# Centred rows and deferred 1/sigma for the two feed-forward layers, with GpSimd's early work in another order

## The chip, the cores and the metric

The kernel runs on one core of a Trainium2 chip, in one launch. The metric is the device time in microseconds (us) of an execution. TensorE multiplies matrices, VectorE (DVE), ScalarE (ACT) and GpSimd (POOL) work on rows, SyncE (SP) issues the DMAs.

## The reference, cut to what matters

Two blocks, each a cross attention and a feed-forward layer, on x of 2 x 256 rows of 512 (float32), with a layer norm without weights ahead of each:

```python
x = x + L0_xattn(_layernorm(x), ctx)     # fake-quantised x and ctx, one matmul
x = x + L0_ffn(_layernorm(x))            # router (top 2 of 8, capacity) and lora
x = x + L1_xattn(_layernorm(x), ctx)     # softmax attention
x = x + L1_ffn(_layernorm(x))            # x W^T + bias + sum over e of (x A^T) Bf^T w

def _layernorm(x, axis=-1, eps=1e-05):
    m = jnp.mean(x, axis=axis, keepdims=True)
    v = jnp.var(x, axis=axis, keepdims=True)
    return (x - m) / jnp.sqrt(v + eps)

# L0_ffn on its normed rows xf
h = xf @ gw1.T + gb1                     # 32 columns
h = (h - mean(h)) * rsqrt(var(h) + LN_EPS) * ln_gamma + ln_beta
gates = relu(h) @ gw2.T + gb2            # top 2, softmax, capacity -> w
out = xf @ weight.T + einsum((xf @ lora_A) * w, lora_B) * ALPHA
```

## The kernel before, in words

The 512 rows are four tiles of 128 (t = 0 to 3; tiles 0 and 1 are batch 0, 2 and 3 are batch 1). `res` holds the residual. Each engine's work is one list written out by hand, which it runs in order; semaphores tie the lists together, so an instruction that waits holds everything behind it on its engine. Float32 products are done as three matmuls of split operands, high by high, high by low and low by high (`three`, L962 to L964): ScalarE rounds a high part, VectorE or GpSimd subtracts it for the low part (`low`, L339).

The four layer norms are called LN1 to LN4. For LN2, LN3 and LN4 the sequence is: VectorE writes `res` (x1 L738, x2 L863, x3 L890) and takes its statistics (L673, L679, L687), GpSimd raises the variance to the power -1/2 (`inverse_root`, L315), VectorE makes the row bias nb = -mean/sigma (`row_bias`, L747), ScalarE makes y = res/sigma + nb (`rows`, L473), TensorE turns y (L1041), ScalarE and VectorE write its high and low parts yT_h (L491) and yT_l (L752). Behind LN2, `first_layer` (L1056 to L1060) makes router and lora columns, `main` the product with the weight, and `lora` adds the experts; x2 adds the sum to `res` together with a row constant sa (from `row_sums`, L725) that belongs to the quantised product. Behind LN4, `last_layer` multiplies by the folded weight weff, and `out` (L897) adds res + bias.

GpSimd's list begins with the split of the key bias (L376, L378), then the root of LN1's first half, the integers of the first two context halves (`ctx_integers`, L334), the root of LN1's second half, the rows vq = sum over k of wk[k] * bq[k] (`bias_rows` L323, `add_bias_rows` L327, with y[2] as scratch), la_l, the root of LN2's first half, wT_l of k = 0, the integers of the other context halves, and on. TensorE's `query_bias` (L993) waits for vq, and ahead of LN2's first turn; the column sums of batch 1 (L1016) wait for the later integers. SP loads the turned context cT once vq is done, into the place of wk and wq.

On ScalarE, `rows(LN2, 0)` and `rows(LN2, 1)` stand behind the second context pass (L451); behind them come wT_high(0), two evacuations and yT_evac. Later `tmp_evac(3)`, `ctx_high` (L481) and the router's relu `hr` (L581), which the gate matmul (L1194) waits for, then the exponentials `gex`. On VectorE, `router_in(t)` adds the router's bias gb1 (L806).

Of the kernel before, what the change touches and what calls it, by code (L numbers as in the profile page):

```python
# [33 lines left out]
ACT = mybir.ActivationFunctionType  # L34
# [55 lines left out]
def two_blocks(nc, x_d, ctx_d, ctxT_d, wq_d, wk_d, wT_d, la_d, lb_d, w1T_d, a_d, b_d, bias_d, vecs_d, out_d):  # L90
    es = ExitStack()
    with es:
# [90 lines left out]
        nmean = sb("nmean", [P, NT])  # L183
        nb = sb("nb", [P, 3 * NT])
        con = sb("con", [P, 16])
# [18 lines left out]
        def V(name, rows=slice(0, P)):  # L204
# [5 lines left out]
            ea_hi eb_hi lb_hi ea_lo eb_lo lb_lo tmpT_hi tmpT_lo fold_sb weff_hi q_hi shift_sum probs p_hi  # L210
            bdot_ready consts wqk_lo var_ready aff_ready aq_ready cr_ready m_lo c_ready sa_read base_ready x1_ready nb_ready y_ready yT_lo
            hb_ready hn_ready onehot gmax_ready tmpw_ready x2_ready weff_sum q_lo nbias p_lo x3_ready out_ready
# [10 lines left out]
        LN1, LN2, LN3, LN4 = (i * NT for i in range(4))  # L223
        YT = {LN2: 0, LN3: NT, LN4: 2 * NT}
        ROOTS = {LN1: 0, LN2: 2, "router": 4, LN3: 5, LN4: 7}
        half = [(b, slice(h * CT // 2, (h + 1) * CT // 2)) for b in range(BATCH) for h in range(2)]
# [69 lines left out]
        def _(pool):  # L296
# [14 lines left out]
            def inverse_root(i, n):  # L311

                seen[0] += n
                pool.wait_ge(S["var_ready"], seen[0])
                nc.gpsimd.tensor_tensor(rstd[:, i:i + n], ve[:, i:i + n], mhalf[:, 0:n], ALU.pow)\  # L315
                    .then_inc(S["rstd_ready"], 1)

            def bias_rows(k):

                pool.wait_ge(d_wk[k], 16)  # L320
                to = vq if k == 0 else y[2]
                own.need(own.n)
                own.mark(nc.gpsimd.tensor_scalar(to[:], wk[:, k, :], V("bq")[:, k:k + 1], 1.0, ALU.mult, ALU.mult))  # L323

            def add_bias_rows(k):
                own.need(own.n)
                ins = nc.gpsimd.tensor_tensor(vq[:], vq[:], y[2][:], ALU.add)  # L327
                ins.then_inc(S["vq_ready"], 1) if k == KT - 1 else own.mark(ins)

            def ctx_integers(i):  # L330

                b, rows = half[i]
                pool.wait_ge(S["cr_ready"], i + 1)
                nc.gpsimd.tensor_scalar(cq[:, b, rows], cu[b][:, rows], 1.0, -(MAGIC + MID), ALU.mult, ALU.add)\  # L334
                    .then_inc(S["cq_ready"], 1)
# [41 lines left out]
            pool.wait_ge(S["bkbc"], 1)  # L377
            nc.gpsimd.tensor_tensor(bk_l[:], bk_rows, bk_h[:].bitcast(F32), ALU.subtract).then_inc(S["bkbc"], 1)  # L378
            inverse_root(LN1, TPB)
            ctx_integers(0)  # L380
            ctx_integers(1)
            inverse_root(LN1 + TPB, TPB)
            bias_rows(0)
            for k in range(1, KT):
                bias_rows(k)
                add_bias_rows(k)
            low("la_hi", 1, "la_lo", la_l[:], la[:], la_h[:])
            inverse_root(LN2, TPB)
            wT_low(0)
# [45 lines left out]
        def _(act):  # L435
# [30 lines left out]
            def rows(ln, t):  # L466

                act.wait_ge(S["nb_ready"], YT[ln] + t + 1)
                if ln == LN2 and t == 2:
                    act.wait_ge(S["vq_ready"], 1)  # L470
                if ln == LN4:
                    act.wait_ge(S["shift_prod"], t + 1)
                nc.scalar.activation(y[t][:], res[:, t, :], ACT.Identity, bias=nb[:, YT[ln] + t:YT[ln] + t + 1],  # L473
                                     scale=rstd[:, ln + t:ln + t + 1]).then_inc(S["y_ready"], 1)

# [71 lines left out]
            ctx_scaled(3)  # L547
            rows(LN2, 0)
            rows(LN2, 1)
            act.wait_ge(S["d_wT"], 16)  # L550
# [14 lines left out]
            tmp_evac(0)  # L565
            rows(LN2, 2)
            rows(LN2, 3)
# [8 lines left out]
            nc.scalar.copy(lb_h[:], lb[:]).then_inc(S["lb_hi"], 1)  # L576
            tmp_evac(3)
            ctx_high(0)
            ctx_high(1)
            act.wait_ge(S["hnT_done"], 1)  # L580
            nc.scalar.activation(hr[:], bank[HN_BANK][:, 0:P], ACT.Relu, bias=V("beta"), scale=V("gamma"))\  # L581
                .then_inc(S["hr_ready"], 1)
            cT_high(0)
            cT_high(1)
            for t in range(NT):
                act.wait_ge(S["gmax_ready"], t + 1)
                nc.scalar.activation(gex[:, t:t + 1], gmax[:, t, 0:1], ACT.Exp, bias=gmax[:, t, 1:2], scale=-1.0)\
                    .then_inc(S["gex_ready"], 1)
            cT_high(2)
            cT_high(3)  # L590

# [37 lines left out]
            p_evac(2)  # L629
            rows(LN4, 0)  # L630
            p_evac(3)
            yT_evac(LN4, 0)
            for t in range(1, NT):
                rows(LN4, t)
                yT_evac(LN4, t)

        @block.vector
        def _(dve):
# [95 lines left out]
            def x1(t):  # L734

                dve.wait_ge(S["base_ready"], t + 1)
                dve.wait_ge(S["l0_done"], t + 1)
                stt(res[:, t, :], bank[t][:], S12, res[:, t, :], ALU.mult, ALU.add).then_inc(S["x1_ready"], 1)  # L738

# [4 lines left out]
            def row_bias(ln, t):  # L744

                dve.wait_ge(S["rstd_ready"], ROOTS[ln] + (t if ln == LN4 else t // TPB) + 1)
                ts(nb[:, YT[ln] + t:YT[ln] + t + 1], mv[:, ln + t, 0:1], rstd[:, ln + t:ln + t + 1], -1.0,  # L747
                   ALU.mult, ALU.mult).then_inc(S["nb_ready"], 1)

# [8 lines left out]
            l0_stats(0)  # L758
            weights_low(2)
            dve.wait_ge(S["consts"], 1)  # L760
            l0_affine(0)
# [19 lines left out]
            l0_round(3)  # L781
            bias_product()
            row_bias(LN2, 0)
            row_bias(LN2, 1)
            query_bias()
            ctx_round(2)
            ctx_round(3)
            rows_low(LN2, 0)
            rows_low(LN2, 1)
            m_low(2)  # L790
            m_low(3)
# [106 lines left out]

# [32 lines left out]
            p_low(2)  # L931
            row_bias(LN4, 0)
            x3(1)
            p_low(3)
            res_statistics(LN4, 1, "x3_ready")
            moments((LN4 + 1,))
            rows_low(LN4, 0)
            row_bias(LN4, 1)
            x3(2)
            res_statistics(LN4, 2, "x3_ready")  # L940
            moments((LN4 + 2,))
            rows_low(LN4, 1)
            row_bias(LN4, 2)
            x3(3)
            res_statistics(LN4, 3, "x3_ready")
            moments((LN4 + 3,))
            rows_low(LN4, 2)
            row_bias(LN4, 3)
            out(0)
            rows_low(LN4, 3)  # L950
            for i in range(1, len(outs)):
                out(i)
# [346 lines left out]
```

## Time and profile before

| | us |
|---|---|
| three runs, median (lowest to highest) | 123.85 (123.44 to 125.37) |
| the profiled execution, its own time | 123.48 |
| its span, first to last instruction | 121.7 |
| TensorE busy in it | 109.4 |
| GpSimd busy in it | 77.3 |
| VectorE busy in it | 73.0 |
| ScalarE busy in it | 66.5 |

The profile is of one execution; its times are from the span's start. PE is TensorE's matmuls, DVE, ACT and POOL are as above. Mean granted TensorE clock over the span: 0.972 of full speed.

### The profile page before, as it was taken

How to read it: one execution, taken by the hardware profiler on the slowest of the kernel's cores; microseconds unless marked ns; L12 is line 12 of the kernel's file. 1: busy time of each engine (PE TensorE's matmuls, PEld its weight loads, DVE VectorE, ACT ScalarE, POOL GpSimd, SP SyncE). 2: the span in 40 equal slices, each digit the busy share in tenths (PEclk: the TensorE clock that was granted, in tenths of full speed). 3: DMA queues.
4: the chain of work that ended last, by engine and by line, in shares of the span. 5: the costliest groups of instructions: out<-in, count | busy, mean ns of one | idle time of the engine just before them, and what ended most of it. 6: DMA issues, size and time to landing. Idle time of an engine off the chain costs nothing.

```text
span 121.7 us, 1802 instructions
## 1 busy us (share of the span) xinstructions
PE 109.4 (90%) x623; PEld 91.1 (75%) x625; DVE 73.0 (60%) x213; ACT 66.5 (55%) x123; POOL 77.3 (64%) x78
## 2 busy tenths in 40 slices
PE   5999986963699999999996996899999999999991
PEld 5987863543496889977784896998888888888890
DVE  0459789992555974538696710843425687687431
ACT  4435797291597348637657565749937332444100
POOL 3231453989388688499958529999999943455000
PEclk9999999999558999999999999999999999999999
DMA  2899999970990000020000000000000000000242
GB/s 94 237 322 359 421 411 416 410 302 8 307 380 3 0 8 0 12 74 0 0 0 0 5 0 3 0 3 5 0 0 0 0 0 0 0 0 5 86 172 86
DMA packets 4185, 12.57 MB, mean 103 GB/s; under 512 B 592, under 2 KB 848, under 8 KB 3664
## 3 DMA queue, kind: packets, MB, share of 16 engines
q1 hardware_dynamic: 4176, 12.45, 27.2%
q8 instruction: 5, 0.08, 0.3%
q14 instruction: 4, 0.03, 0.1%
HBM read 11.40 MB, written 1.05 MB: 102 GB/s over the span
## 4 chain that ended last, share of the span: by engine, by line
PE 62%; POOL 11%; ACT 7%; DMA 6%; SPq 4%; issue 4%; DVE 4%; POOLq 0%; DVEq 0%; ACTq 0%
PE bank L962 12%; PE bank L964 12%; PE bank L963 12%; DMA ctx<-in_ctx 6%; PE bank L1041 4%; PE bank L1094 3%; POOL vq L327 3%; ACT y L473 3%; POOL y L323 2%; ACT cu L451 2%; PE bank L1057 2%; PE bank L1119 2%; POOL rstd L315 2%; PE bank L1056 2%; PE bank L1060 2%
## 5 line engine op out<-in xcount | busy, mean ns | idle before, releaser
L315 POOL TENSOR_TENSOR rstd<-ve,mhalf 128x2 f32<-128x2 f32 (+2 forms) x11 | 8.5, 769 | 20.5 <-DVE ve L687 12.1
L752 DVE TENSOR_TENSOR yT_l<-bank,yT_h 128x512 fp32r<-128x512 f32 x12 | 8.0, 689 | 14.0 <-ACT yT_h L491 14.0
L473 ACT ACTIVATE y<-res,nb,rstd 128x512 f32<-128x512 f32 x12 | 9.4, 812 | 10.9 <-DVE nb L747 10.9
L339 POOL TENSOR_TENSOR cT_l<-cT,cT_h 128x512 fp32r<-128x512 f32 x8 | 10.2, 1305 | 0.0
L339 POOL TENSOR_TENSOR ctx_l<-ctx,ctx_h 128x512 fp32r<-128x512 f32 x8 | 10.1, 1302 | 0.0
L491 ACT CAST yT_h<-bank 128x512 fp32r<-128x512 f32 x12 | 6.7, 584 | 6.0 <-PE bank L1041 5.9
L1041 PE MATMUL bank<-ident,y 128*128 128x128 f32 x48 | 7.7, 300 | 2.1 <-ACT y L473 2.1
L1119 PE MATMUL bank<-yT_h,m_h 128*128 128x256 f32 x32 | 8.2, 290 | 1.2 <-ACT yT_h L491 1.2
L1041 PEld LDWEIGHTS bank<-ident,y 128*128 128x128 f32 x48 | 6.2, 154 | 3.8 <-ACT y L473 3.2
L673 DVE BATCH_NORM_STATS2 st<-res 128x6 f32<-128x512 f32 x12 | 8.1, 687 | 0.2
L1120 PE MATMUL bank<-yT_h,m_l 128*128 128x256 f32 x32 | 8.0, 283 | 0.0
L1119 PEld LDWEIGHTS bank<-yT_h,m_h 128*128 128x128 f32 x32 | 6.1, 190 | 1.7 <-issue 1.7
L367 POOL TENSOR_TENSOR prod<-y,u_bc 128x512 f32<-128x512 f32 x4 | 5.1, 1284 | 3.3 <-ACT prod L516 2.8
L962 PE MATMUL bank<-weff_h,yT_h 128*128 128x512 f32 (+1 forms) x20 | 7.2, 361 | 0.0
L964 PE MATMUL bank<-weff_h,yT_l 128*128 128x512 f32 (+1 forms) x20 | 7.0, 349 | 0.0
L963 PE MATMUL bank<-weff_l,yT_h 128*128 128x512 f32 (+1 forms) x20 | 6.9, 347 | 0.0
L339 POOL TENSOR_TENSOR wT_l<-wT,wT_h 128x512 fp32r<-128x512 f32 x4 | 5.0, 1278 | 3.0 <-ACT wT_h L477 3.0
L962 PE MATMUL bank<-wT_h,yT_h 128*128 128x512 f32 x16 | 6.7, 417 | 0.0
L962 PE MATMUL bank<-ctx_h,p_h 128*128 128x512 f32 x16 | 6.6, 414 | 0.0
L646 DVE TENSOR_TENSOR wq_l<-wq,wq_h 128x512 fp32r<-128x512 f32 x4 | 2.7, 686 | 6.1 <-ACT wq_h L438 6.1
L962 PE MATMUL bank<-cT_h,q_h 128*128 128x512 f32 x16 | 6.3, 396 | 0.0
L964 PE MATMUL bank<-ctx_h,p_l 128*128 128x512 f32 x16 | 6.3, 393 | 0.0
(180 smaller groups left out, 346.5 us busy)
## 6 DMA issues: line engine op xcount, KB each, us to landing
ctx<-in_ctx SPq DMA_DIRECT2D x4, 512.0 KB, 9.0
cT<-in_ctxT SPq DMA_DIRECT2D x2, 1024.0 KB, 6.5
wq<-in_wq SPq DMA_DIRECT2D x4, 256.0 KB, 5.7
wk<-in_wk SPq DMA_DIRECT2D x4, 256.0 KB, 6.1
x<-in_x SPq DMA_DIRECT2D x2, 512.0 KB, 7.7
wT<-in_wT SPq DMA_DIRECT2D x1, 1024.0 KB, 12.2
w1T<-in_w1T SPq DMA_DIRECT2D x1, 1024.0 KB, 17.1
out<-res SPq DMA_DIRECT2D x3, 256.0 KB, 2.0
```

The lines of the kernel that those rows point to most:

```text
L315: nc.gpsimd.tensor_tensor(rstd[:, i:i + n], ve[:, i:i + n], mhalf[:, 0:n], ALU.pow)\
L339: nc.gpsimd.tensor_tensor(lo, raw, hi.bitcast(F32), ALU.subtract).then_inc(S[lo_sem], 1)
L473: nc.scalar.activation(y[t][:], res[:, t, :], ACT.Identity, bias=nb[:, YT[ln] + t:YT[ln] + t + 1], scale=rstd[:, ln + t:ln + t + 1]).then_ ...
L491: nc.scalar.copy(yT_h[:, :, t, :], bank[t][:].rearrange("p (k t) -> p k t", k=KT))\
L673: made[i] = own.mark(nc.vector.bn_stats(st[:, i, :], row))
L752: tt(yT_l[:, :, t, :], bank[t][:].rearrange("p (k t) -> p k t", k=KT), yT_h[:, :, t, :].bitcast(F32), ALU.subtract).then_inc(S["yT_lo"], 1)
L962: mm(out, sh, mh, start=first and i == 0, stop=False)
L963: mm(out, sh, ml, start=False, stop=False)
L964: ins = mm(out, sl, mh, start=False, stop=last and i == n - 1)
L1041: ins = nc.tensor.transpose(to[:, k * P:(k + 1) * P], y[t][:, k * P:(k + 1) * P], ident[:])
L1119: mm(to, m_h[:, k, cols], high[:, k, :], start=k == 0, stop=False)
L1120: mm(to, m_l[:, k, cols], high[:, k, :], start=False, stop=False)
```

## The change

For LN2 and LN4, ScalarE makes y = xsum - 512 res (`centred`), which is -512 times the centred row. The row sum xsum comes out of the instruction that writes `res` (accum_out of x1 and x3), so y needs neither the statistics nor the root. The factor nrs = -1/(512 sigma) (`row_scale` on VectorE) is multiplied in later: where the router's columns get their bias (`router_in`), in x2, and in `out`. Since x2's one multiplier is now nrs, the row constant sa is added to `res` by four ScalarE passes of their own (`add_row_sum`). LN3 keeps the old form. On GpSimd, two of the four parts of vq go ahead of LN1's first root, the third ahead of its second, the fourth behind it, LN2's root goes ahead of la_l, and vq's scratch is `prod`. VectorE's `bias_product` goes to the start of its list, and ScalarE's cT_high(0) and (1) behind the exponentials.

```diff
@@ gpsimd: bias_rows, add_bias_rows
-                to = vq if k == 0 else y[2]
+                to = vq if k == 0 else prod
...
-                ins = nc.gpsimd.tensor_tensor(vq[:], vq[:], y[2][:], ALU.add)
+                ins = nc.gpsimd.tensor_tensor(vq[:], vq[:], prod[:], ALU.add)
@@ gpsimd: list
+            bias_rows(0)
+            bias_rows(1)
+            add_bias_rows(1)
             inverse_root(LN1, TPB)
             ctx_integers(0)
             ctx_integers(1)
+            bias_rows(2)
+            add_bias_rows(2)
             inverse_root(LN1 + TPB, TPB)
-            bias_rows(0)
-            for k in range(1, KT):
-                bias_rows(k)
-                add_bias_rows(k)
+            bias_rows(3)
+            add_bias_rows(3)
+            inverse_root(LN2, TPB)
             low("la_hi", 1, "la_lo", la_l[:], la[:], la_h[:])
-            inverse_root(LN2, TPB)
             wT_low(0)
             ctx_integers(2)
             ctx_integers(3)
@@ scalar
-                if ln == LN2 and t == 2:
-                    act.wait_ge(S["vq_ready"], 1)
...
+            def centred(ln, t):
+                act.wait_ge(S["x1_ready" if ln == LN2 else "x3_ready"], t + 1)
                 if ln == LN4:
                     act.wait_ge(S["shift_prod"], t + 1)
+                nc.scalar.activation(y[t][:], res[:, t, :], ACT.Identity, bias=xsum[:, SUMS[ln] + t:SUMS[ln] + t + 1],
+                                     scale=-float(D)).then_inc(S["y_ready"], 1)
+            def add_row_sum(t):
+                act.wait_ge(S["y_ready"], t + 1)
+                act.wait_ge(S["sa_read"], t + 1)
+                act.wait_ge(S["nrs_ready"], t + 1)
+                nc.scalar.activation(res[:, t, :], res[:, t, :], ACT.Identity, bias=sa[:, t:t + 1]).then_inc(S["sa_added"], 1)
@@ scalar: list (rows becomes centred for LN2 and LN4 in the same places)
             tmp_evac(3)
+            for t in range(NT):
+                add_row_sum(t)
             ctx_high(0)
             ctx_high(1)
...
-            cT_high(0)
-            cT_high(1)
             for t in range(NT):
                 act.wait_ge(S["gmax_ready"], t + 1)
...
-            cT_high(2)
-            cT_high(3)
+            for i in range(KT):
+                cT_high(i)
@@ vector
-                stt(res[:, t, :], bank[t][:], S12, res[:, t, :], ALU.mult, ALU.add).then_inc(S["x1_ready"], 1)
+                stt(res[:, t, :], bank[t][:], S12, res[:, t, :], ALU.mult, ALU.add, accum_out=xsum[:, t:t + 1])\
+                    .then_inc(S["x1_ready"], 1)
...
+            def row_scale(ln, t):
                 dve.wait_ge(S["rstd_ready"], ROOTS[ln] + (t if ln == LN4 else t // TPB) + 1)
+                ts(nrs[:, SUMS[ln] + t:SUMS[ln] + t + 1], rstd[:, ln + t:ln + t + 1], -1.0 / D, None, ALU.mult)\
+                    .then_inc(S["nrs_ready"], 1)
@@ vector: router_in, x2, x3, out
-                tt(hraw[:, t, :], bank[LA_BANK[t % 2]][:, 0:HID], V("gb1"), ALU.add).then_inc(S["hb_ready"], 1)
+                dve.wait_ge(S["nrs_ready"], t + 1)
+                stt(hraw[:, t, :], bank[LA_BANK[t % 2]][:, 0:HID], nrs[:, t:t + 1], V("gb1"), ALU.mult, ALU.add)\
+                    .then_inc(S["hb_ready"], 1)
...
-                stt(res[:, t, :], bank[t][:], sa[:, t:t + 1], res[:, t, :], ALU.add, ALU.add).then_inc(S["x2_ready"], 1)
+                dve.wait_ge(S["sa_added"], t + 1)
+                stt(res[:, t, :], bank[t][:], nrs[:, t:t + 1], res[:, t, :], ALU.mult, ALU.add).then_inc(S["x2_ready"], 1)
...
-                stt(res[:, t, :], bank[AV_BANK[t]][:], sm[:, 4, t:t + 1], res[:, t, :], ALU.mult, ALU.add)\
+                stt(res[:, t, :], bank[AV_BANK[t]][:], sm[:, 4, t:t + 1], res[:, t, :], ALU.mult, ALU.add,
+                    accum_out=xsum[:, NT + t:NT + t + 1])\
...
-                tt(res[:, t, cols], bank[FIN_BANK[i]][:, cols], resb[:, t, cols], ALU.add).then_inc(S["out_ready"], 1)
+                dve.wait_ge(S["nrs_ready"], NT + t + 1)
+                stt(res[:, t, cols], bank[FIN_BANK[i]][:, cols], nrs[:, NT + t:NT + t + 1], resb[:, t, cols], ALU.mult, ALU.add)\
+                    .then_inc(S["out_ready"], 1)
@@ vector: list (LN2; for LN4 row_scale follows the next tile's moments)
             weights_low(2)
+            bias_product()
             dve.wait_ge(S["consts"], 1)
             l0_affine(0)
...
-            bias_product()
-            row_bias(LN2, 0)
-            row_bias(LN2, 1)
             query_bias()
             ctx_round(2)
             ctx_round(3)
             rows_low(LN2, 0)
             rows_low(LN2, 1)
+            row_scale(LN2, 0)
+            row_scale(LN2, 1)
...
             router_in(0)
-            row_bias(LN2, 2)
-            row_bias(LN2, 3)
             router_in(1)
             rows_low(LN2, 2)
             rows_low(LN2, 3)
+            row_scale(LN2, 2)
+            row_scale(LN2, 3)
```

## Rows read from the trace of the kernel before

**Rows 1.** The page: busy tenths in 40 slices of 3.04 us

```profile
PE   5999986963699999999996996899999999999991
...
PEclk9999999999558999999999999999999999999999
```

**Rows 2.** Busy us by stretch (instructions); then clock, DMA share, GB/s

```profile
38.00:46.00 8.00, 8.00 (x50) 6.00 (x50) 6.25 (x22) 3.78 (x8) 6.36 (x7) 1.00 0.01 3
...
103.00:116.00 13.00, 13.00 (x66) 10.76 (x65) 8.03 (x19) 4.80 (x7) 5.46 (x6) 1.00 0.06 21
```

**Rows 3.** The chain of waits, 21 to 42 us: start us, us, what

```profile
21.53 0.70 POOL vq L323
...
29.39 1.50 POOL la_l L339
30.89 0.67 POOL rstd L315
...
37.15 0.70 PE bank L1060 x4
...
40.95 0.11 PE bank L1057
...
41.51 0.45 PE bank L1060 x4
```

**Rows 4.** GpSimd in order of time: start, us, instruction, idle before it

```profile
17.56 1.14 POOL L334 TENSOR_SCALAR cq<-cu 128x1024 bf16<-128x1024 f32 x1 [0.64 <-DVE cu L712]
20.83 0.70 POOL L315 TENSOR_TENSOR rstd<-ve,mhalf 128x2 f32<-128x2 f32 x1 [2.12 <-DVE ve L685]
...
23.16 1.30 POOL L327 TENSOR_TENSOR vq<-vq,y 128x512 f32<-128x512 f32 x1
...
33.94 1.28 POOL L339 TENSOR_TENSOR wT_l<-wT,wT_h 128x512 fp32r<-128x512 f32 x1 [2.39 <-ACT wT_h L477]
35.19 2.06 POOL L334 TENSOR_SCALAR cq<-cu 128x1024 bf16<-128x1024 f32 x2
```

**Rows 5.** ScalarE in order of time, 25 to 36 us

```profile
25.52 2.37 ACT L451 ACTIVATE cu<-ctx,vecs,con 128x1024 f32<-128x1024 f32 x2
31.83 1.52 ACT L473 ACTIVATE y<-res,nb,rstd 128x512 f32<-128x512 f32 x2 [3.94 <-DVE nb L747]
33.26 0.60 ACT L477 CAST wT_h<-wT 128x512 fp32r<-128x512 f32 x1
...
34.35 1.05 ACT L491 CAST yT_h<-bank 128x512 fp32r<-128x512 f32 x2
```

**Rows 6.** TensorE in order of time

```profile
29.45 1.05 PE L993 MATMUL bank<-ones,vq 128*128 128x1 f32 x8 [3.06 <-POOL vq L327]
...
37.91 0.81 PE L1016 MATMUL bank<-cq,ones_b 128*128 128x512 bf16 x3
...
76.37 0.35 PE L1119 MATMUL bank<-yT_h,m_h 128*128 128x256 f32 x1 [1.23 <-ACT yT_h L491]
```

**Rows 7.** Stretches as in rows 2, where the granted clock changes

```profile
30.50:31.00 0.50, 0.50 (x5) 0.50 (x6) 0.00 (x0) 0.00 (x0) 0.50 (x2) 0.72 1.03 164
...
37.00:38.00 1.00, 0.93 (x6) 0.88 (x7) 0.69 (x1) 1.00 (x3) 0.44 (x2) 0.73 0.00 0
```

**Rows 8.** ScalarE in order of time, 50 to 54 us

```profile
50.75 1.14 ACT L481 CAST ctx_h<-ctx 128x512 fp32r<-128x512 f32 x2
53.92 0.46 ACT L581 ACTIVATE hr<-bank,vecs 128x128 f32<-128x128 f32 x1 [2.02 <-PE bank L1190]
```

**Rows 9.** x1 in time; then groups: count, busy us, mean ns, idle

```profile
23.53 1.40 DVE L738 SCALAR_TENSOR_TENSOR res<-bank,con,res 128x512 f32<-128x512 f32 x2
...
L516 ACT ACTIVATE prod<-prod 128x512 f32<-128x512 f32 x4 | 2.5, 636 | 2.9 <-POOL prod L367 2.9
L897 DVE TENSOR_TENSOR res<-bank,resb 128x256 f32<-128x256 f32 x2 | 0.8, 424 | 1.8 <-PE bank L964 1.8
L516 ACT ACTIVATION_READ_ACCUMULATOR prod<-prod 128x1 f32 x4 | 0.8, 196 | 0.0
```

More of the change, by code:

```diff
@@ L183, in two_blocks @@
         nmean = sb("nmean", [P, NT])
-        nb = sb("nb", [P, 3 * NT])
+        nb = sb("nb", [P, NT])
+        xsum = sb("xsum", [P, 2 * NT])
+        nrs = sb("nrs", [P, 2 * NT])
         con = sb("con", [P, 16])
@@ L210, in two_blocks @@
             ea_hi eb_hi lb_hi ea_lo eb_lo lb_lo tmpT_hi tmpT_lo fold_sb weff_hi q_hi shift_sum probs p_hi
-            bdot_ready consts wqk_lo var_ready aff_ready aq_ready cr_ready m_lo c_ready sa_read base_ready x1_ready nb_ready y_ready yT_lo
+            bdot_ready consts wqk_lo var_ready aff_ready aq_ready cr_ready m_lo c_ready sa_read base_ready x1_ready nb_ready nrs_ready sa_added y_ready yT_lo
             hb_ready hn_ready onehot gmax_ready tmpw_ready x2_ready weff_sum q_lo nbias p_lo x3_ready out_ready
@@ L224, in two_blocks @@
         YT = {LN2: 0, LN3: NT, LN4: 2 * NT}
+        SUMS = {LN2: 0, LN4: NT}
         ROOTS = {LN1: 0, LN2: 2, "router": 4, LN3: 5, LN4: 7}
@@ L466, in rows @@
             def rows(ln, t):
-                act.wait_ge(S["nb_ready"], YT[ln] + t + 1)
-                if ln == LN2 and t == 2:
-                    act.wait_ge(S["vq_ready"], 1)
+                act.wait_ge(S["nb_ready"], t + 1)
+                nc.scalar.activation(y[t][:], res[:, t, :], ACT.Identity, bias=nb[:, t:t + 1],
+                                     scale=rstd[:, ln + t:ln + t + 1]).then_inc(S["y_ready"], 1)
+            def centred(ln, t):
+                act.wait_ge(S["x1_ready" if ln == LN2 else "x3_ready"], t + 1)
                 if ln == LN4:
                     act.wait_ge(S["shift_prod"], t + 1)
-                nc.scalar.activation(y[t][:], res[:, t, :], ACT.Identity, bias=nb[:, YT[ln] + t:YT[ln] + t + 1],
-                                     scale=rstd[:, ln + t:ln + t + 1]).then_inc(S["y_ready"], 1)
+                nc.scalar.activation(y[t][:], res[:, t, :], ACT.Identity, bias=xsum[:, SUMS[ln] + t:SUMS[ln] + t + 1],
[5 more added lines that the diff above has]
+                nc.scalar.activation(res[:, t, :], res[:, t, :], ACT.Identity, bias=sa[:, t:t + 1]).then_inc(S["sa_added"], 1)
             def wT_high(k):
@@ L547, in _ @@
             ctx_scaled(3)
-            rows(LN2, 0)
-            rows(LN2, 1)
+            centred(LN2, 0)
+            centred(LN2, 1)
             act.wait_ge(S["d_wT"], 16)
@@ L565, in _ @@
             tmp_evac(0)
-            rows(LN2, 2)
-            rows(LN2, 3)
+            centred(LN2, 2)
+            centred(LN2, 3)
             tmp_evac(1)
@@ L629, in _ @@
             p_evac(2)
-            rows(LN4, 0)
+            centred(LN4, 0)
             p_evac(3)
@@ L633, in _ @@
             for t in range(1, NT):
-                rows(LN4, t)
+                centred(LN4, t)
                 yT_evac(LN4, t)
@@ L744, in row_bias @@
             def row_bias(ln, t):
+                dve.wait_ge(S["rstd_ready"], ROOTS[ln] + t // TPB + 1)
+                ts(nb[:, t:t + 1], mv[:, ln + t, 0:1], rstd[:, ln + t:ln + t + 1], -1.0,
+                   ALU.mult, ALU.mult).then_inc(S["nb_ready"], 1)
+            def row_scale(ln, t):
                 dve.wait_ge(S["rstd_ready"], ROOTS[ln] + (t if ln == LN4 else t // TPB) + 1)
-                ts(nb[:, YT[ln] + t:YT[ln] + t + 1], mv[:, ln + t, 0:1], rstd[:, ln + t:ln + t + 1], -1.0,
-                   ALU.mult, ALU.mult).then_inc(S["nb_ready"], 1)
+                ts(nrs[:, SUMS[ln] + t:SUMS[ln] + t + 1], rstd[:, ln + t:ln + t + 1], -1.0 / D, None, ALU.mult)\
+                    .then_inc(S["nrs_ready"], 1)
             def rows_low(ln, t):
@@ L931, in _ @@
             p_low(2)
-            row_bias(LN4, 0)
             x3(1)
@@ L936, in _ @@
             moments((LN4 + 1,))
+            row_scale(LN4, 0)
             rows_low(LN4, 0)
-            row_bias(LN4, 1)
             x3(2)
@@ L941, in _ @@
             moments((LN4 + 2,))
+            row_scale(LN4, 1)
             rows_low(LN4, 1)
-            row_bias(LN4, 2)
             x3(3)
@@ L946, in _ @@
             moments((LN4 + 3,))
+            row_scale(LN4, 2)
             rows_low(LN4, 2)
-            row_bias(LN4, 3)
             out(0)
             rows_low(LN4, 3)
+            row_scale(LN4, 3)
             for i in range(1, len(outs)):
```

## The prediction

> **What bounds the kernel now.** I read the page's slices first. TensorE is busy nearly all the time; the one long weakness lies between 20 and 38 us, the same place where the granted clock falls from 9 to 5 tenths [rows 1]. Behind it there is nothing to win: from 38 to 46 us TensorE is busy 8.00 of 8.00 us, and from 103 to 116 us, where the second feed-forward layer runs, 13.00 of 13.00 [rows 2]. So the LN4 half of the change (centring by x3's row sum, 1/sigma in the last addition) works where TensorE never waits for a row; I give it no gain. The LN2 half is where the time is.
>
> The chain of waits says what happens there [rows 3]. From 21.53 us it runs through GpSimd alone: the query-bias rows vq (seven operations), then la_l at 29.39, then the power that makes rstd at 30.89, and only then VectorE's nb and ScalarE's y at 31.83. ScalarE stood idle 3.94 us before that y, and had been done with its earlier work, the second context pass, at 25.52 + 2.37 = 27.89 [rows 5]. TensorE stood idle 3.06 us for vq, until 29.45, so its previous matmul ended at 26.39 [rows 6]. The clock fell near 30.75 (0.72 over the half microsecond from 30.50) and came back near 37.5 (0.73 over 37 to 38) [rows 7]. Two waits, one on vq and one on rstd, both at the end of GpSimd's queue, and a half-speed stretch of some 6.75 us behind them.
>
> **The change, part by part.** *vq earlier.* A multiply costs 0.70 us and an add 1.30 [rows 3, 4]. Tiles 0 and 1 of it (two multiplies, an add) move ahead of the first root, when GpSimd has only the bk split behind it; tile 2 moves behind the second context half, which ends at 17.56 + 1.14 = 18.70. GpSimd idles 2.12 us there until the root at 20.83, and 0.70 + 1.30 plus two gaps of 0.07 ends at 20.84, so the root of LN1's second half keeps its time. Tile 3 then follows that root: 21.53 + 0.70 + 1.30 and small gaps make vq ready at 23.7 instead of 29.4. TensorE can go on at 26.39 without the 3.06 us wait. Cover gone: had the roots slipped by the 2.0 us, the second pair of quantised rows would be late by as much. VectorE's bias product also moves ahead; it is a few small operations in a queue that waits for GpSimd's root then.
>
> *y earlier.* centred waits for x1 and its row sum, not for rstd and nb. ScalarE's own queue is then the last to arrive: y starts at 27.89 less the usual overlap, say 27.85, against 31.83: 4.0 us earlier. The ScalarE operations behind it keep their distances [rows 5]: wT_h at +1.43, 0.60 long, so done at 29.88; yT_h at +2.52, so the first is done near 30.95.
>
> *What is late next.* On TensorE, the first layer of tile 0 starts near 31.0 and takes at full clock 8 x 0.11 + 0.45 = 1.35 us (the same group at half clock is the 0.70 at 37.15) [rows 3], so it ends at 32.4; then come the column sums of batch 1. Those need the context integers, which stand in GpSimd's queue behind wT_low(0), which waits for wT_h: 29.88 + 1.28 + 2.06 = 33.2 [rows 4, 5]. GpSimd's LN2 root (moved ahead of la_l) and la_l take 0.67 + 1.50 and start once x1, which ends at 24.93, has its statistics; that is done before 29.88 with over a microsecond to spare. The last two of the four column sums run after 33.2; three recorded ones took 0.81, so 0.5 for two: end 33.7. Before, they ended at 37.91 + 0.81 = 38.7 [rows 6]. Gain 5.0 us; 4.0 of it is y's start and 1.0 the lost half-clock stretch. From there to the end of that layer TensorE is the bound [rows 2], so 5.0 is handed on. The second half's y (tiles 2 and 3) loses the same wait on rstd and nb and can only come sooner.
>
> *Row sums by accum_out.* No row shows VectorE reading out an accumulator. The nearest is ScalarE's read, 196 ns [rows 9]. The two x1 of the second half lie on the way to tiles 2 and 3, so 0 to 0.4 us; below nothing is excluded, as the pass over the data is the same. I take 0.2. The first two end at 23.53 + 1.40 = 24.93, 2.9 us ahead of ScalarE's readiness: nothing [rows 5, 9].
>
> *1/sigma on the products.* router_in's addition becomes one with a multiply in the same pass; row_scale takes row_bias's place with as many operations, and behind the low rows. No cost on the path. The kernel's last addition, 256 columns, is on it: 424 ns now. The form it becomes is that of x1, where two passes of 512 columns took 1.40 us, 0.35 for each 256 columns with the start-up shared out; so 0, bounds -0.05 and 0.1 [rows 9].
>
> *add_row_sum.* Four new ScalarE passes over 128x512 stand between tmp_evac(3) and ctx_high. In a row of such passes one adds 0.52 (plain cast, the second of the pair at 50.75) to 0.70 (two per-row operands, the second of the pair at 31.83); here there is one per-row operand, and the 636 ns single pass with none says the low end is not reached [rows 5, 8, 9]. I take 0.62: 2.5 us, bounds 2.1 and 2.8. Queued behind them is hr, the router's relu, which waits on TensorE's transpose and gates the gate matmul and the top-2 chain. ScalarE's idle time ahead of hr is 2.02 us [rows 8], so 0.1 to 0.8 us sticks out. cT_high(0) and (1), moved behind the exponentials, start behind hr either way. TensorE has a little of main(3) queued ahead of the gate: I take 0.3. x2 waits for these passes too, but they are done long before lora.
>
> *Moved DMA.* SP's cT loads wait for u_done and vq_ready; they go out about 3 us sooner and are read only behind the router's exponentials. Nothing.
>
> Sum, against the profiled execution's own 123.48 us: -5.0 + 0.2 + 0.3 = -4.5, so 119.0. The three timed runs have a median of 123.85, 0.37 more; I carry that over: **119.4 us**. Bounds of the unknown terms: -0.2 - 0.2 - 0.05 and 0.2 + 0.5 + 0.1, so 118.9 to 120.2 for this case alone.
>
> **Rivals.** *A: the forecast*, clock at full throughout.
>
> *B: the clock falls once more, briefly.* Between 26.39 and 31.0 TensorE does the bias columns, sixteen transposes and waits. For it: in the kernel before, the clock stayed at half from 30.75 on while TensorE did little but transposes, and came back only while the first layer's matmuls ran, one of whose half-speed groups stands at 37.15 [rows 3, 7]. Against it: the longest wait left, the one for y, is at most 28.65 - 26.39 - 1.05 = 1.2 us, transposes not yet taken off, and a wait of 1.23 us ahead of 76.37 left the clock at full [rows 1, 6]. If it falls near 30.7 and comes back when the first layer has run, the first layer costs another 1.0 us and the first column sums are slower, and the 0.4 us that they waited for GpSimd is used up: +0.9, 120.3. The Trainium skill, "TensorE: Matmul & The Clock Gate", section "Part 4: PE-mode transpose", states that transposes do not count as busy for the clock in the way that matmuls do; by that rule B would be the likelier of the two. The trace agrees only so far: during the transposes that followed the y of 31.83 the clock did not rise, but nothing shows it falling during transposes.
>
> *C: it falls and stays low as long as before, 6.75 us.* From 31.0 to 37.5 half the work is lost, 3.25 us, less the 0.4: +2.85, 122.2.
>
> *D: GpSimd sets the stage.* If its moved operations and VectorE hold each other up, or wT_low(0) starts late, the context integers come at 34.2 instead of 33.2, and all behind them: +1.0, 120.4. For it: GpSimd is one pass from being last, by the sum above; against it: it idles twice before 33 us.
>
> *E: slower.* One mechanism: the clock falls at 30.7 and TensorE, whose matmuls from there to 44 us would all run at half speed, does not get it back. Each microsecond costs half of one; the gain is eaten when (4.5 + 0.4) x 2 = 9.8 us are at half speed. At twice the former stretch, 13.5 us, it costs 6.35: 125.7. Against it: the former stretch ended while the first layer of tile 0 ran, not behind it [rows 3, 7].
>
> *F: it doesn't do what it says*: y comes no earlier because another input holds ScalarE, say the second context half. Its rows show ScalarE at work from 25.52 without a wait, so it would take a transfer that the earlier order hid; then no change, 123.85.
>
> **How the numbers follow.** Chances: A 0.52, B 0.20, D 0.12, C 0.11, E 0.03, F 0.02. The likeliest gives 119.4. The range takes in A with its bounds, B and D with most of theirs: 118.4 to 121.2, leaving out C, E, F and the tails. Two per cent, about what a measurement of this kernel tells from no change, is 2.48 us, so faster by that much means under 121.37: A, B and D, 0.84; within: C, F and most of the tails, 0.13; slower by that much would take 126.3, the far end of E, and what I don't foresee: 0.03.
>
> **What would show it.** Right, step by step: vq done near 23.7; no TensorE wait on vq; y's first row near 27.85 behind the context pass, with no releaser on VectorE; column sums of batch 1 ending near 33.7, waiting on GpSimd's integers; hr waiting on nothing but its queue, 0.1 to 0.8 us late; LN4's part of TensorE as full as before. Wrong: a granted clock under 1.00 between 28 and 45 us (B, C, E), integers after 34 (D), x1 passes that take much more than 0.75 + 0.2 us, or VectorE's early subtractions stretched by GpSimd's work beside them, which would delay everything from 10 us on.

## The result and the profile after

| | before | changed |
|---|---|---|
| timed, four runs each: median (lowest to highest), us | 123.64 (123.18 to 125.37) | 119.10 (118.94 to 119.41) |
| the profiled execution, its own time, us | 123.48 | 119.41 |
| its span, us | 121.7 | 117.6 |

The changed kernel takes 0.9648 of the time of the kernel before (95% interval 0.9607 to 0.9688). Forecast were 119.4 us. This ratio and all below compare runs of the chip's faster state, so the run of 125.37 us, which fell into the slower one, is left out of it.

The page's two slice rows of the changed kernel stand against [rows 1]:

```profile
PE   5999996798879999999978995999999999999990
...
PEclk9999999999999999999999999999999999999999
```

A slice is 2.94 us here. Where TensorE was busy for three tenths at the worst, around 29 us, the slices from 26.5 to 35.3 us now have eight, eight and seven, and the two fives of the granted clock are gone.

TensorE of the changed kernel in order of time (start, us, instruction, idle before it), against [rows 3, 6]:

```profile
23.60 0.47 PE L992 MATMUL bank<-wq_h,bk_h 128*128 128x512 f32 x1
...
26.44 0.94 PE L1023 MATMUL bank<-ones,vq 128*128 128x1 f32 x8
...
28.75 1.27 PE L1071 MATMUL bank<-ident,y 128*128 128x128 f32 x8 [0.58 <-ACT y L483]
...
31.02 0.31 PE L1086 MATMUL bank<-la_h,yT_h 128*128 128x160 f32 x1 [0.56 <-ACT yT_h L508]
...
32.80 0.38 PE L1046 MATMUL bank<-cq,ones_b 128*128 128x512 bf16 x1 [0.24 <-POOL cq L337]
33.59 0.60 PE L1046 MATMUL bank<-cq,ones_b 128*128 128x512 bf16 x2 [0.41 <-POOL cq L337]
...
41.42 1.04 PE L1071 MATMUL bank<-ident,y 128*128 128x128 f32 x8
...
50.29 0.41 PE L1224 MATMUL bank<-vecs,hr 128*128 128x32 f32 x2 [0.23 <-ACT hr L600]
```

The bias columns begin at 26.44 with no wait where they waited 3.06 us for vq. Four small waits are left in their place: 0.58 for y, 0.56 for yT_h, 0.24 and 0.41 for GpSimd's integers.

GpSimd of the changed kernel in order of time, against [rows 3, 4]:

```profile
22.55 1.27 POOL L330 TENSOR_TENSOR vq<-vq,prod 128x512 f32<-128x512 f32 x1
...
26.84 1.00 POOL L318 TENSOR_TENSOR rstd<-ve,mhalf 128x2 f32<-128x2 f32 x1 [3.02 <-DVE ve L704]
27.52 1.69 POOL L342 TENSOR_TENSOR la_l<-la,la_h 128x640 fp32r<-128x640 f32 x1
...
29.90 1.60 POOL L342 TENSOR_TENSOR wT_l<-wT,wT_h 128x512 fp32r<-128x512 f32 x1 [0.69 <-ACT wT_h L494]
31.47 2.07 POOL L337 TENSOR_SCALAR cq<-cu 128x1024 bf16<-128x1024 f32 x2
```

vq is ready at 22.55 + 1.27 = 23.82, the integers at 31.47 + 2.07 = 33.54.

ScalarE and then VectorE of the changed kernel, against [rows 5, 8, 9]:

```profile
25.71 2.37 ACT L457 ACTIVATE cu<-ctx,vecs,con 128x1024 f32<-128x1024 f32 x2
27.99 1.32 ACT L483 ACTIVATE y<-res,xsum 128x512 f32<-128x512 f32 x2
29.22 0.60 ACT L494 CAST wT_h<-wT 128x512 fp32r<-128x512 f32 x1
...
46.28 2.56 ACT L491 ACTIVATE res<-res,sa 128x512 f32<-128x512 f32 x4
...
49.78 0.45 ACT L600 ACTIVATE hr<-bank,vecs 128x128 f32<-128x128 f32 x1
```

```profile
23.73 0.74 DVE L755 SCALAR_TENSOR_TENSOR res<-bank,con,res 128x512 f32<-128x512 f32 x1
24.40 0.08 DVE L755 DVE_READ_ACCUMULATOR res<-bank,con,res 128x1 f32 x1
24.40 0.74 DVE L755 SCALAR_TENSOR_TENSOR res<-bank,con,res 128x512 f32<-128x512 f32 x1
...
27.79 2.57 DVE L729 TENSOR_SCALAR cu<-cu 128x1024 f32<-128x1024 f32 x2
...
115.00 0.48 DVE L926 SCALAR_TENSOR_TENSOR res<-bank,nrs,resb 128x256 f32<-128x256 f32 x1 [0.95 <-PE bank L994]
```

y stands directly behind the context pass, as forecast, without a wait.

**Where the time went.** Three marks on TensorE cut the span into parts that every kernel of this study has: the start of the key bias, the second turn (y of tiles 2 and 3 through the identity) and the gate matmul on hr. These are the rows of the kernel before for the three marks:

```profile
23.40 0.47 PE L962 MATMUL bank<-wq_h,bk_h 128*128 128x512 f32 x1
...
45.95 1.03 PE L1041 MATMUL bank<-ident,y 128*128 128x128 f32 x8
...
54.43 0.41 PE L1194 MATMUL bank<-vecs,hr 128*128 128x32 f32 x2
```

Distances in us, each the difference of two such starts in that kernel's profiled execution, the last to the end of the span:

| | key bias starts | to second turn | to gate | to end | span |
|---|---|---|---|---|---|
| before | 23.40 | 22.55 | 8.48 | 67.3 | 121.7 |
| changed | 23.60 | 17.82 | 8.87 | 67.3 | 117.6 |
| GpSimd's order alone | 23.21 | 17.77 | 8.49 | 67.3 | 116.8 |
| centring alone | 23.30 | 21.27 | 8.87 | 67.4 | 120.8 |
| changed, LN4 in the old form | 23.72 | 17.80 | 8.86 | 67.3 | 117.7 |
| before, TensorE filled | 23.84 | 21.72 | 8.49 | 67.3 | 121.3 |
| changed, integers first | 23.45 | 17.08 | 8.87 | 67.3 | 116.7 |
| changed, row sum early | 23.49 | 17.81 | 8.48 | 67.3 | 117.1 |
| GpSimd's order and integers first | 23.44 | 17.85 | 8.48 | 67.2 | 117.0 |
| changed, integers first, row sum early | 23.36 | 17.08 | 8.48 | 67.3 | 116.2 |

Changed against before: 4.73 us less in the stage to the second turn, 0.39 more to the gate, nothing in the rest, and a key bias that started 0.20 later. The key bias started between 23.19 and 23.89 us over all the kernels profiled, the changed kernel itself at 23.60 and, in another execution, 23.32; so the distances compare two profiles better than their spans do.

### The profile page after: what moved, and what is told of

Its sections match the earlier page's. It is cut to its first block, busy times and chain, and to the rows that moved or that the text cites. A ratio compares the mean times of both kernels' runs of the same rounds, so it can differ in the third digit from the quotient of the medians.

```text
span 117.6 us, 1825 instructions
## 1 busy us (share of the span) xinstructions
PE 107.3 (91%) x623; PEld 88.0 (75%) x625; DVE 74.3 (63%) x221; ACT 67.7 (58%) x127; POOL 78.5 (67%) x78
## 4 chain that ended last, share of the span: by engine, by line
PE 56%; DVE 14%; ACT 13%; POOL 6%; DMA 4%; issue 3%; SPq 1%; ACTq 0%; DVEq 0%; POOLq 0%
PE bank L992 12%; PE bank L994 11%; PE bank L993 11%; DMA wq<-in_wq 4%; PE bank L1124 4%; PE bank L1071 3%; DVE st L690 3%; POOL rstd L318 2%; ACT cu L457 2%; DVE qt L724 2%; ACT y L475 2%; PE bank L1149 2%; POOL cq L337 2%; ACT res L491 2%; PE bank L1153 2%
## 5 line engine op out<-in xcount | busy, mean ns | idle before, releaser
L1071 PE MATMUL bank<-ident,y 128*128 128x128 f32 x48 | 7.1, 277 | 1.6 <-ACT y L475 0.9
L1071 PEld LDWEIGHTS bank<-ident,y 128*128 128x128 f32 x48 | 5.5, 140 | 3.3 <-ACT y L475 1.6
L337 POOL TENSOR_SCALAR cq<-cu 128x1024 bf16<-128x1024 f32 x4 | 4.7, 1181 | 2.5 <-DVE cu L729 2.5
L994 PE MATMUL bank<-wT_h,yT_l 128*128 128x512 f32 x16 | 6.3, 392 | 0.0
```

The lines of the kernel that those rows point to most:

```text
L994: ins = mm(out, sl, mh, start=False, stop=last and i == n - 1)
L1071: ins = nc.tensor.transpose(to[:, k * P:(k + 1) * P], y[t][:, k * P:(k + 1) * P], ident[:])
```

## The experiments

The first four kernels ran on one chip, the next four on another occasion, and the last four on a third, each time beside the kernel before.

**GpSimd's order alone.** The kernel before with the new GpSimd list, vq's scratch in `prod` (so that ScalarE's wait for vq, which guarded the old one, goes) and `bias_product` at the head of VectorE's list; rows stay normed, nothing of the centring.

```diff
+            bias_rows(0)
+            bias_rows(1)
+            add_bias_rows(1)
             inverse_root(LN1, TPB)
             ctx_integers(0)
             ctx_integers(1)
+            bias_rows(2)
+            add_bias_rows(2)
             inverse_root(LN1 + TPB, TPB)
-            bias_rows(0)
-            for k in range(1, KT):
-                bias_rows(k)
-                add_bias_rows(k)
+            bias_rows(3)
+            add_bias_rows(3)
+            inverse_root(LN2, TPB)
             low("la_hi", 1, "la_lo", la_l[:], la[:], la_h[:])
-            inverse_root(LN2, TPB)
```

> The kernel before with GpSimd's new order alone (and vq's scratch and the bias product's place, which belong to it); rows stay normed by rstd and nb. Theory T1, that the order of GpSimd's list carries the gain: vq near 23.8 us, LN2's root near 27 to 28, nb right behind it and y near 28.2, only 0.2 later than with centred rows; no extra ScalarE passes ahead of the router's relu, so 0.4 us less there; clock 1.00. Time 118.6 to 119.3, not slower than the changed kernel (119.1). Rival T2, that centring carries it: y still waits for a root at the end of GpSimd's list, time 121 to 123.

Measured: 118.79 us (118.55 to 118.90), 0.9661 of before (0.9614 to 0.9707). The whole gain is here, without one centred row. The rows of this kernel by time, from GpSimd, VectorE, ScalarE and TensorE:

```profile
23.21 0.47 PE L963 MATMUL bank<-wq_h,bk_h 128*128 128x512 f32 x1
...
25.33 2.37 ACT L454 ACTIVATE cu<-ctx,vecs,con 128x1024 f32<-128x1024 f32 x2
...
26.42 1.00 POOL L315 TENSOR_TENSOR rstd<-ve,mhalf 128x2 f32<-128x2 f32 x1 [3.01 <-DVE ve L688]
...
27.46 0.33 DVE L748 TENSOR_SCALAR nb<-mv,rstd 128x1 f32<-128x1 f32 x2
...
27.71 1.52 ACT L474 ACTIVATE y<-res,nb,rstd 128x512 f32<-128x512 f32 x2
29.13 0.60 ACT L478 CAST wT_h<-wT 128x512 fp32r<-128x512 f32 x1
...
29.81 1.27 POOL L339 TENSOR_TENSOR wT_l<-wT,wT_h 128x512 fp32r<-128x512 f32 x1 [1.03 <-ACT wT_h L478]
...
40.98 1.04 PE L1042 MATMUL bank<-ident,y 128*128 128x128 f32 x8
...
49.47 0.41 PE L1195 MATMUL bank<-vecs,hr 128*128 128x32 f32 x2
```

With the root ahead of la_l, rstd is there at 27.42 and VectorE writes the two nb from 27.46 on, 0.33 us in all. One nb takes 0.20 us in this kernel, so the first is there near 27.66; the context pass ends at 25.33 + 2.37 = 27.70, and y starts at 27.71 without a wait that the profile would show. nb is in time by some 0.04 us. y starts 4.50 us behind the key bias (27.71 - 23.21); centred rows start 4.39 behind it (27.99 - 23.60), since they too stand behind the context pass. The stage is 17.77 against 17.82 us.

**Centring alone.** The changed kernel with GpSimd's old list.

```diff
-            bias_rows(0)
-            bias_rows(1)
-            add_bias_rows(1)
             inverse_root(LN1, TPB)
...
+            bias_rows(0)
+            for k in range(1, KT):
+                bias_rows(k)
+                add_bias_rows(k)
             low("la_hi", 1, "la_lo", la_l[:], la[:], la_h[:])
+            inverse_root(LN2, TPB)
```

> The changed kernel with GpSimd's list in its old order. T1: y leaves near 28.0, but TensorE's list has the vq product ahead of LN2's turns, so it idles 3 us until 29.4 as before, the granted clock falls near 30.7, and the integers of the second context half come near 35: 1.5 to 2.5 us of the gain at most, 121 to 122.3. T2: y's early start is what counts, 119 to 120.

Measured: 122.61 us (121.65 to 123.50, ten runs), 0.9945 (0.9897 to 0.9992): within two per cent of before. That is still less gain than the 121 to 122.3 us of T1, and far from the 119 to 120 of T2. ScalarE and TensorE of this kernel:

```profile
27.68 1.32 ACT L480 ACTIVATE y<-res,xsum 128x512 f32<-128x512 f32 x2
```

```profile
29.37 1.87 PE L1020 MATMUL bank<-ones,vq 128*128 128x1 f32 x8 [3.09 <-POOL vq L330]
...
44.57 1.03 PE L1068 MATMUL bank<-ident,y 128*128 128x128 f32 x8
```

y starts at 27.68, as early as it ever does, and it helps little: TensorE stands 3.09 us at the bias columns, which are ahead of the first turn in its list and wait for vq until 29.37. Of the stage 22.55 - 21.27 = 1.28 us is won, of which the gate loses 0.39.

**LN4 in the old form.** The changed kernel with normed rows, nb and the plain last addition back for LN4.

```diff
-                stt(res[:, t, cols], bank[FIN_BANK[i]][:, cols], nrs[:, NT + t:NT + t + 1], resb[:, t, cols], ALU.mult, ALU.add)\
+                tt(res[:, t, cols], bank[FIN_BANK[i]][:, cols], resb[:, t, cols], ALU.add)\
...
-            centred(LN4, 0)
+            rows(LN4, 0)
...
-            row_scale(LN4, 0)
+            row_bias(LN4, 0)
```

> The changed kernel with LN4 in the old form (nb, normed rows, plain last addition), LN2 as changed. Forecast: TensorE waits for no LN4 row in either form, so the same time, 119.1, less 0.06 for the shorter last addition. Rival: the earlier y of LN4 frees ScalarE or VectorE for the last layer, and taking it back costs 0.5 us or more.

Measured: 119.10 us (118.94 to 119.47), the median of the changed kernel to the hundredth; the part from the gate to the end is 67.3 us in either.

**TensorE filled.** The kernel before, with products of ones into a bank that nobody reads, where TensorE waits for vq and for y. Nothing of the computation is changed; if the half clock costs time, the filled kernel should be faster.

```diff
             key_bias()
+            for _ in range(52):
+                mm(bank[WARM_BANK][:, 0:P], ones_b[:], ones_b[:], start=True, stop=True)
             query_bias()
             turn_quantised(2)
+            for _ in range(16):
+                mm(bank[WARM_BANK][:, 0:P], ones_b[:], ones_b[:], start=True, stop=True)
```

> The kernel before with 52 matmuls of 128x128 bf16 ones into a free bank behind the key bias, and 16 more behind the third quantised turn, which TensorE does while it waits; nothing else changes and no result of theirs is read. If the low clock in itself cost 1.0 of the 5.0 us, the clock stays at 1.00 and the time is 0.8 to 1.2 us less, 122.5 to 122.9. Rival: the stage is bound by GpSimd and ScalarE all the same, so the clock stays up and the time does not move by more than 0.3.

Measured: 122.89 us (122.46 to 123.30, ten runs), 0.9993 (0.9969 to 1.0017). The page's clock row and two marks of its TensorE:

```profile
PEclk9999999999999999999999999999999999999999
```

```profile
23.84 0.47 PE L962 MATMUL bank<-wq_h,bk_h 128*128 128x512 f32 x1
...
45.56 1.03 PE L1041 MATMUL bank<-ident,y 128*128 128x128 f32 x8
```

The clock stays at its upper level, 2.4 GHz, and the stage is 22.55 - 21.72 = 0.83 us shorter. The time doesn't show it: the ratio gives 0.1 us, and by the interval at most 0.3% is won, 0.4 us. That is the rival's time (122.89 lies in the other's range only because the kernel before was faster on this occasion too); its reason, that the stage stays as long, is not what the profile shows. In the profiled execution the key bias started 0.44 later, which is half of it; whether the longer TensorE program is the reason stays open, since the starts spread by as much without it. The runs of centring alone speak for a price of the half clock: four of its ten had a mean granted clock of 0.984 to 0.986 and took 121.65 to 121.93 us, the six at 0.970 to 0.972 took 122.57 to 123.50.

**What is left in the changed kernel.** Two waits can be taken off: the integers that the column sums wait for (0.24 and 0.41 us), and the four row-sum passes ahead of hr.

```diff
@@ integers first (GpSimd)
-            wT_low(0)
             ctx_integers(2)
             ctx_integers(3)
-            for k in range(1, KT):
+            for k in range(KT):
                 wT_low(k)
@@ row sum early (ScalarE, behind ea_h; tiles 2 and 3 stay behind tmp_evac(3))
                 nc.scalar.copy(ea_h[:, r, :], ea[:, r, :]).then_inc(S["ea_hi"], 1)
+            for t in range(TPB):
+                add_row_sum(t)
...
-            for t in range(NT):
+            for t in range(TPB, NT):
                 add_row_sum(t)
```

> The changed kernel with GpSimd's integers of the second context half ahead of wT_low(0). Theory: GpSimd sets the column sums of batch 1, which wait for integers done at 33.5; the integers need only VectorE's rounding, done near 30.4, so they end near 31.5 to 32.5, the sums run behind the first layer at 32.4 to 33.3 and the time falls by 0.6 to 1.2 us, to 117.9 to 118.5. Rival: the low parts of m on VectorE (done near 33.6) hold the quantised products, so less than 0.4 us comes out.

> The changed kernel with two of the four passes that add the row constant (tiles 0 and 1) moved to where ScalarE idles 1.8 us, ahead of the first lora evacuation. Theory: the four passes delay the router's relu and so the gate by 0.4 us; with two of them gone from there the relu waits on its transpose again: 0.3 to 0.4 us less, 118.7 to 118.8. Rival: the gate chain has slack, nothing moves.

> The changed kernel with both: integers first and two row-constant passes early. If the two gains lie in different stages they add: e5's and e6's, 117.6 to 118.1.

Measured: integers first 118.76 us (118.51 to 118.83), 0.9634 (0.9569 to 0.9699); row sum early 119.06 (118.88 to 119.14), 0.9659 (0.9594 to 0.9723); both 118.01 (117.59 to 118.49), 0.9572 (0.9494 to 0.9650). GpSimd with the integers first, then ScalarE with the row sums early:

```profile
29.70 2.42 POOL L337 TENSOR_SCALAR cq<-cu 128x1024 bf16<-128x1024 f32 x2 [0.64 <-DVE cu L728]
32.09 5.01 POOL L342 TENSOR_TENSOR wT_l<-wT,wT_h 128x512 fp32r<-128x512 f32 x4
```

```profile
46.16 1.34 ACT L491 ACTIVATE res<-res,sa 128x512 f32<-128x512 f32 x2
...
49.27 0.46 ACT L602 ACTIVATE hr<-bank,vecs 128x128 f32<-128x128 f32 x1 [0.74 <-PE bank L1222]
```

The integers come at 32.12 instead of 33.54 and the stage is 0.74 us shorter, so they did set its end. With two passes moved, ScalarE waits for the router's transpose again (0.74 us) and the way to the gate is back at 8.48. Both together move the profile by both amounts. The times show less: against the 119.10 of the changed kernel, which ran on another occasion, integers first takes 0.34 us less (0.6 to 1.2 were expected), row sum early 0.04 (0.3 to 0.4), both 1.09 (1.0 to 1.5). So each gain by itself is shown in the profile and not in the time.

**GpSimd's order and integers first**, with normed rows:

> The kernel before with GpSimd's new order alone and the integers ahead of wT_low(0), no centred rows at all. If order is all there is to gain, 117.6 to 118.4, the best so far. Rival: without centring the root and nb of LN2's second half come too late for TensorE once the stage is shorter, and it is slower than e5.

Measured: 119.18 us (118.81 to 119.40), 0.9672 (0.9603 to 0.9740): no faster than GpSimd's order alone, where 117.6 to 118.4 were expected. ScalarE, GpSimd and VectorE of this kernel in order of time:

```profile
8.59 0.62 ACT L440 CAST wq_h<-wq 128x512 fp32r<-128x512 f32 x1 [3.21 <-DMA wq<-in_wq]
...
17.84 3.09 POOL L334 TENSOR_SCALAR cq<-cu 128x1024 bf16<-128x1024 f32 x2 [2.44 <-DVE cu L712]
...
22.92 0.72 POOL L315 TENSOR_TENSOR rstd<-ve,mhalf 128x2 f32<-128x2 f32 x1
...
23.67 0.46 DVE L702 TENSOR_SCALAR aff<-nmean,rstd,vecs 128x1 f32<-128x1 f32 x2 [0.37 <-POOL rstd L315]
...
28.40 1.52 ACT L473 ACTIVATE y<-res,nb,rstd 128x512 f32<-128x512 f32 x2
```

The same of GpSimd's order alone:

```profile
6.53 0.62 ACT L441 CAST wq_h<-wq 128x512 fp32r<-128x512 f32 x1 [1.25 <-DMA wq<-in_wq]
...
17.37 1.15 POOL L334 TENSOR_SCALAR cq<-cu 128x1024 bf16<-128x1024 f32 x1 [0.63 <-DVE cu L713]
...
20.65 0.72 POOL L315 TENSOR_TENSOR rstd<-ve,mhalf 128x2 f32<-128x2 f32 x1
```

The root of LN1's second half ran at 22.92, behind the third multiply and addition of vq, where GpSimd's order alone, whose list is the same up to there, ran it at 20.65. What differs lies ahead of it: a part of wq landed 2 us later (ScalarE's cast of it at 8.59 instead of 6.53), VectorE's list came late behind it, and GpSimd was done with the first integers at 20.93 instead of 18.52. VectorE's variances were there at 20.78, so the gap that the multiply and the addition had been put into was gone, and they held the root up by 2.0 us. The prediction named this lost cover for vq, and said that the quantised rows would be late by as much; VectorE had other work until then and stood only 0.37 us, and y started 4.96 behind the key bias instead of 4.50. Whether the late transfer belongs to this kernel or to this one execution stays open, and so does why the other three runs, which were not profiled, are no faster.

**The third part of vq behind that root**, with integers first: on normed rows, and on the changed kernel with the row sum early. Beside them ran the changed kernel and GpSimd's order once more, unaltered.

```diff
-            bias_rows(2)
-            add_bias_rows(2)
             inverse_root(LN1 + TPB, TPB)
+            bias_rows(2)
+            add_bias_rows(2)
             bias_rows(3)
```

> The kernel before with GpSimd's new order, the later integers ahead of wT_low(0), and the third part of vq behind the root of LN1's second half instead of ahead of it. In e7 that root ran at 22.92 instead of 20.7 and y came 0.7 us later than in e1. If the two operations ahead of the root did that, the root is back within 0.3 us of VectorE's variances, vq still comes ahead of the key bias's end, and the stage from key bias to second turn takes 17.0 to 17.2: time 117.8 to 118.2, without any centred row. Rival: e7's loss came from its normed rows, and it stays at 119.

> As e8 (changed kernel, integers first, two row-constant passes early), with the same move of the third part of vq. 117.8 to 118.1, like e11; rival: vq now ends too near the key bias's end and TensorE waits for it.

> The changed kernel itself, unaltered, on the same chip as the next three. 119.1 again; from the start of the key bias to the second turn of rows 17.8 us, from there to the gate 8.87.

> The same kernel as e1, beside the changed kernel on one chip. If centring adds nothing and its four extra passes cost 0.39 us, it is 0.2 to 0.5 us faster than e9; rival: the 0.3 between e1 and the changed kernel was the spread of their starts, and they are equal.

| six runs each | us | against before |
|---|---|---|
| the changed kernel | 119.28 (119.12 to 120.85) | 0.9714 (0.9662 to 0.9766) |
| GpSimd's order alone | 118.72 (118.55 to 118.91) | 0.9645 (0.9621 to 0.9668) |
| order, integers, vq behind the root | 118.96 (118.20 to 119.35) | 0.9661 (0.9621 to 0.9702) |
| changed, all three | 118.68 (117.77 to 119.45) | 0.9634 (0.9587 to 0.9682) |

All six runs of GpSimd's order alone lie below the lowest of the changed kernel. The third kernel in its profile (GpSimd, then ScalarE):

```profile
17.60 1.14 POOL L334 TENSOR_SCALAR cq<-cu 128x1024 bf16<-128x1024 f32 x1 [0.63 <-DVE cu L712]
20.87 0.70 POOL L315 TENSOR_TENSOR rstd<-ve,mhalf 128x2 f32<-128x2 f32 x1 [2.12 <-DVE ve L685]
```

```profile
27.94 1.52 ACT L473 ACTIVATE y<-res,nb,rstd 128x512 f32<-128x512 f32 x2
```

The root is early again, and y starts 4.49 behind its key bias (23.45). That the move of the third part did this is not shown: in this execution the integers ended at 18.74, and with the third part ahead of it the root of GpSimd's order alone ran at 20.65 and 20.63 in its two profiles.

The stage took 17.38 us in the third kernel and 17.05 in the fourth, both less than in GpSimd's order alone. The medians don't follow, and both lie above the 118.2 at most that was expected: three of the six runs of the third kernel, at 119.24 to 119.35, had a mean granted clock of 0.985, and its other three, at 118.20 to 118.67, one of 0.997 or more; of the fourth, one run had 0.985, and the other five took 117.77 to 118.83. No version here is shown to beat GpSimd's order alone; the lowest median, 118.01, is that of the changed kernel with integers first and row sum early, which did not run beside it.

## Why the prediction held, and where it did not

**The bound.** The chain through GpSimd (vq, la_l, rstd) was what the stage hung on, and TensorE is full behind it: the second turn came 45.95 - 41.42 = 4.53 us earlier and all of it reached the end but the 0.39 at the gate.

**vq earlier.** Forecast 23.7, measured 23.82, and the wait of 3.06 us is gone. Shown by both halves: order alone wins 4.78 us of the stage, and centring without it meets the same wait (3.09).

**y earlier: the step that failed.** The time was nearly right (27.85 forecast, 27.99 measured), and y does stand behind ScalarE's own context pass; what the 4.0 us were put down to was not right. The prediction gave them to centring, because a centred row does not wait for rstd and nb. But the same change moves LN2's root ahead of la_l, and with that alone the first nb is there near 27.66, when ScalarE comes free at 27.70. Either edit takes this wait away, the order with hardly anything to spare; only GpSimd's order takes away the one on vq as well. So centring buys nothing here, and pays for its row sums. That the time came out all the same is luck in this step, as both edits lead to the same start of y. What was left out was to work out when nb would be ready with the new list alone: the prediction itself had LN2's root and la_l done over a microsecond before 29.88.

Centring does shorten y: its two passes take 1.32 us, normed ones 1.52, and wT_h is done 6.22 us behind the key bias (29.82 - 23.60) instead of 6.52 (29.73 - 23.21). In the changed kernel wT_l, which took 1.60 instead of 1.27, uses that up. With the integers ahead of wT_l it is left over: 17.05 us for the stage with centred rows, 17.38 with normed ones, in the profiles of the last two kernels. Their times (118.68 and 118.96) overlap too far to show it.

**Column sums.** Forecast 33.7, measured 33.59 + 0.60 = 34.19, waiting on GpSimd's integers as the prediction said. Of the 0.49 us between, wT_l makes 0.32 (1.60 instead of 1.28) and the two column sums 0.10 (0.60 instead of 0.50). This is rival D at a third of its size, and integers first gives 0.74 back.

**The 1.0 us for the clock.** In the stage the filled kernel shows 0.83 of it; in the time it shows at most 0.4. That less half clock goes with less time is seen in the runs of centring alone; that it is worth 1.0 us in the changed kernel is not shown.

**The smaller terms.** The accumulator's readout was taken at 0.2 and costs nothing: it is 0.08 us long, and the two x1 of the first half start 24.40 - 23.73 = 0.67 apart and end at 25.14, 1.41 behind their start, as the 1.40 for two without it [rows 9]; those of the second half, which the term was for, take 1.42 in either kernel. The four row-sum passes take 2.56 (2.5 forecast) and hold the gate by 0.39 (0.3); TensorE's own wait for hr is 0.23 of it. The last addition is 0.06 longer (0.48 against 0.424; forecast 0, within its bounds). The LN4 half moves nothing, as said.

**The sum.** Forecast -4.5 for the profiled execution; its time fell by 123.48 - 119.41 = 4.07, its span by 4.1: stage -4.73 (forecast -5.0 + 0.2), gate +0.39, rest 0.04, start +0.20. In the medians the fall is 4.54. For the profiled execution itself 119.0 were forecast and 119.41 measured, the slowest of its four runs; the forecast of 119.4 is 0.3 above the median of 119.1. That the sum is so near is in part luck: the column sums came 0.49 late, and against that stands the readout's 0.2, which was never paid. A difference of 0.3 is also about what the start of the key bias moved between the two profiled executions of the changed kernel (23.60 and 23.32).

**Rival B, the clock.** In the profile the clock is 1.00 throughout, also from 26.44 to 31.02, where TensorE did only bias columns, transposes and waits of 0.56 and 0.58 us, and at least 0.998 over the span in every other profile of a kernel with the new list. The rule of the Trainium skill, "TensorE: Matmul & The Clock Gate", "Part 4: PE-mode transpose", that transposes don't count as busy for the clock in the way that matmuls do, would have made B the likelier; these profiles don't bear that out. But B is not nothing: of ten timed runs of the changed kernel, one had a mean clock of 0.971 and took 120.85 us, 1.4 above the next, and of the 42 runs of the other kernels with the new list six had 0.985 and took 118.83 to 119.45. None of these was profiled, so where the clock fell in them stays open.

## What to carry to other kernels

When a change has a visible half (new arithmetic that drops a dependency) and an inconspicuous one (a list in another order), run each half alone: here the order did all the work, and the arithmetic, as the change has it, added four passes that cost 0.39 us. Before crediting an operation with a wait that it no longer has, work out when that wait would have ended anyway in the new order. And what is moved ahead of a short operation that others wait for, here a root, wants the gap it is put into in every execution: 2.0 us of work fitted a gap of 2.12, and where a transfer landed 2 us later the gap was gone and the next engine stood.

## What was not expected of the hardware

VectorE's readout of an accumulator is an instruction of its own, 0.08 us, and lies beside the pass that follows (both start at 24.40); ScalarE's took 0.196 [rows 9].

VectorE and GpSimd held each other up more than I had allowed: VectorE's context rounding took 2.57 us for its two passes, beside la_l of 1.69 us and wT_l of 1.60, which had taken 1.54 (1.50 in the chain) and 1.28 before [rows 3, 4]. The rounding alone, in the kernel before, took 1.28; and in GpSimd's order alone, where it ended at 29.93, just as wT_l began (29.81), wT_l took 1.27. The Trainium skill, "SBUF — State Buffer", "SBUF: two separate sides", states that the two engines share a pair of ports, and that whichever starts first, GpSimd or a VectorE instruction in a two-port mode or with two inputs in SBUF, holds it for the whole instruction while the other waits. The rows agree in kind: la_l, which started first at 27.52, ran to 29.21, and VectorE's rounding, begun at 27.79, was 30.36 before it was done.
